# A gated attention and mixture-of-experts layer: the front of the attention planned anew, with sums of exps from a column of ones and gate scores from the attention

## The diff under test

The sums of exps no longer come from ScalarE's accumulator: v gets a ninth extra column, of ones, and the gate columns and that one are multiplied in a matmul of their own (`attend_gate`), for both batches. x times the gate weights (`x_gate`) is made for both batches, and batch 1's gate scores come from these; the products of step 12 and `gate_pair` go. Batch 1's first variance moves from VectorE to GpSimd, the mean of Wq from VectorE to ScalarE; the high parts of weights 0, 5 and 6 move from ScalarE to GpSimd. The passes over zeros between the attention's matmuls go. The lists of all engines are put in a new order; the down-projections' lag, `hid_done`, `high_done` and `spread_step` stay. The core of the diff:

```diff
+DS = DX + 1
+HIGH_BY_POOL = (0, 5, 6)
# sync
-            sp.dma_start(par_b[:], params_b).then_inc(s_par_b, 16)
# gpsimd
             power(0, 0, slice(0, T))
-            power(1, 1, slice(0, T))
+            w_high(0)
             w_low(0)
...
+            pool.wait_ge(s_stats1, T)
+            pool.tensor_tensor(out=part_gap[:], in0=stats[:, 1, :, 1], in1=stats[:, 1, :, 4], op=ALU.subtract).then_inc(s_var1, 1)
...
+            pool.tensor_tensor(out=rstd[:, 1], in0=var_eps[:, 1], in1=minus_half[:], op=ALU.pow).then_inc(s_rstd, 1)
+            power(1, 2, HALF_TILES[0])
+            pool.wait_ge(s_xn, T // 2)
+            w_low(1)
+            power(2, 2, HALF_TILES[1])
+            pool.wait_ge(s_xn, T)
+            w_low(2)
...
+            for h in range(3, 11):
+                if h in HIGH_BY_POOL:
+                    w_high(h)
                 w_low(h)
-            power(4, 3, slice(0, T))
+            power(3, 3, slice(0, T))
             w_low(11)
# scalar
-                act.activation(e_row[:, b, i], sim[:, b, i], ACT.Exp, bias=top[:, b, i:i + 1],
-                               accum_out=e_sum[:, b, i:i + 1]).then_inc(s_exp, 1)
+                act.activation(e_row[:, b, i], sim[:, b, i], ACT.Exp, bias=top[:, b, i:i + 1]).then_inc(s_exp, 1)
...
+            x_columns(1)
             w_high(1)
-            x_columns(1)
             act.wait_ge(s_xgps, 1)
...
-            for h in range(2, 5):
-                w_high(h)
+            w_high(2)
             x2_high(0, 0, HALF_COLS[0])
+            w_high(3)
+            w_high(4)
+            exps(1, 0, T + 1)
+            exps(1, 1, T + 1)
             x2_high(0, 1, HALF_COLS[1])
-            for i in range(T):
-                exps(1, i, T + 1 + i // 2)
+            exps(1, 2, T + 2)
+            exps(1, 3, T + 2)
             act.activation(table_load[:], minus_half[:], ACT.Silu)
-            exp_columns(1, 3, 0, T)
...
-                if s == 0:
+                if s == 1:
+                    exp_columns(1, 3, 0, T)
                     gap(0)
-                if 5 + s < HALVES:
+                if 7 <= 5 + s < HALVES:
                     w_high(5 + s)
# vector
+            def gate_scores(b):
+                part = sc_part if b == 0 else sc[:, 1]
+                chain(dve.tensor_tensor(part, ps_og[b][:, :, 0:E], e_inv[:, b].unsqueeze(2).broadcast_to([P, T, E]), ALU.mult))
+                dve.wait_ge(s_xg[b], 1)
+                dve.tensor_tensor(sc[:, b], part, xg[:, b], ALU.add).then_inc(s_sc[b], 1)
...
-            variances(1, all_tiles)
...
             all_noted()
+            normalise_half(0)
             part_stats(B, 2, x2[:, 0, 2])
-            normalise_half(0)
-            dve.wait_ge(s_xg, 1)
-            score_0(1)
-            score_0(0)
             part_stats(B, 3, x2[:, 0, 3])
...
                 if s == 3:
-                    dve.wait_ge(s_exp, 2 * T)
-                    inverses(1, all_tiles)
-                    dve.wait_ge(s_o, 4)
-                    all_noted()
+                    inverses(2, 1, all_tiles)
+                    gate_scores(1)
+                if s == 4:
+                    dve.wait_ge(s_o, 5)
                     residual_tile(1, 0)
                     residual_tile(1, 1)
-                if s == 4:
+                if s == 5:
                     residual_tile(1, 2)
                     residual_tile(1, 3)
                     all_noted()
                     part_stats(B + 1, 0, x2[:, 1, 0])
                     part_stats(B + 1, 1, x2[:, 1, 1])
-                if s == 5:
+                if s == 6:
                     part_stats(B + 1, 2, x2[:, 1, 2])
                     part_stats(B + 1, 3, x2[:, 1, 3])
                     variances(B + 1, all_tiles)
# tensor
+            def attend_gate(b, i):
+                return pe.matmul(ps_og[b][:, i], e_col[:, b, i * P:(i + 1) * P], v_row[:, b, D:DS], start=True, stop=True)
+
+            def x_gate(b, i):
+                return pe.matmul(ps_xg[b][:, i * E:(i + 1) * E], x_col[:, b, i * P:(i + 1) * P], gate_c, start=True, stop=True)
...
                 for part, ready in enumerate((s_h1, s_h2)):
+                    if s == 2 and part == 1:
+                        pe.wait_ge(s_xg[1], 1)
+                    if s == 4 and part == 1:
+                        prob_transposes(0)
...
-            x2_transpose(0, 2)
-            x2_transpose(0, 3).then_inc(s_x2t, 1)
             pe.wait_ge(s_xlo, 1)
             for part in range(2):
                 up_part(0, part, False, x2_lo, first, stop=True)
                 up_part(1, part, False, x2_lo, first, stop=True)
+            for i in range(2):
+                x_gate(1, i)
+            pe.wait_ge(s_top, T + 1)
+            score(1, 2)
+            score(1, 3).then_inc(s_sim, 1)
+            x2_transpose(0, 2)
+            x2_transpose(0, 3).then_inc(s_x2t, 1)
+            for i in range(2, T):
+                last = x_gate(1, i)
...
                     for i in range(T):
                         last = exp_transpose(1, i)
                     last.then_inc(s_et, 1)
+                if s == 3:
                     pe.wait_ge(s_ec, 4)
+                    for i in range(T):
+                        last = attend_gate(1, i)
+                    last.then_inc(s_og, 1)
+                if s == 4:
+                    pe.wait_ge(s_sc[1], 1)
                     for i in range(T):
                         last = attend(1, i)
                     last.then_inc(s_o, 1)
-                if s == 3:
-                    prob_transposes(0)
...
-                if s == 12:
-                    pe.wait_ge(s_xlo, 3)
-                    pe.wait_ge(s_gp, 2)
-                    gate_scores().then_inc(s_sc, 1)
```

More of the change, by code:

```diff
@@ L115, in build @@
         v_col = sb("v_col", [P, B * J])
-        v_row = sb("v_row", [J, B, DX])
-        xg = sb("xg", [P, T, E])
+        v_row = sb("v_row", [J, B, DS])
+        xg = sb("xg", [P, B, T, E])
         stats = sb("stats", [P, 2 * B, T, 6])
@@ L121, in build @@
         rstd = sb("rstd", [P, 2 * B, T])
+        part_sum = sb("part_sum", [P, T])
+        part_gap = sb("part_gap", [P, T])
         x_col = sb("x_col", [P, B, TOK])
@@ L165, in build @@
         ps_k, ps_a, ps_c, ps_v = H1[0], H1[1], H2[0], H2[1]
-        ps_vc, ps_g, ps_xg = H2[1], Y[1][:, 0:E], PB[1]
+        ps_vc, ps_g = H2[1], Y[1][:, 0:E]
+        ps_xg = [H2[0][:, 0:T * E], PB[1][:, 0:T * E]]
         ps_x = [PB[0], Y[1]]
         ps_sim = [[PB[1], Y[0], H1[0], H1[1]], [Y[1]] * T]
-        ps_e = [[PB[0], H1[0], PB[0], PB[0]], [Y[1]] * T]
-        ps_o = [[H1[1], H2[0], Y[0], H2[1]], [Y[1]] * T]
+        ps_e = [[PB[0], H2[0], PB[0], PB[0]], [Y[1]] * T]
+        ps_o = [[PB[1], H2[1], H1[0], H1[1]], [Y[1]] * T]
+        ps_og = [Y[b][:, 0:T * (DS - D)].rearrange("p (i n) -> p i n", n=DS - D) for b in range(B)]
         ps_x2 = [[PB[1], PB[1], PB[0], PB[0]], [Y[1]] * T]
-        ps_gate, ps_prob = Y[1], [Y[0], Y[1]]
+        ps_prob = [Y[0], Y[1]]
         room = [Y[b][:, 160:] for b in range(B)]
@@ L179, in build @@
         prob_0 = room[0][:, 192:224].rearrange("p (i e) -> p i e", e=E)
-        gap_0 = room[0][:, 224:228]
+        gap_0, gap_1 = [r[:, 224:228] for r in room]
+        sc_part = room[0][:, 256:288].rearrange("p (i e) -> p i e", e=E)
         ps_rest = H1[bank_of(STEPS - 2)]
@@ L194, in build @@
         s_scratch, s_spread = sem("probs_in_scratch"), [sem(f"probs_spread{q}") for q in range(E // 2)]
-        s_const, s_zeros, s_gates, s_gp = sem("pool_consts"), sem("zeros_ready"), sem("gates_ready"), sem("gate_pair_ready")
-        s_kps, s_k, s_wq = sem("k_psum"), sem("k_ready"), sem("wq_centred_ready")
+        s_const, s_zeros, s_gates, s_gp = sem("pool_consts"), sem("zeros_ready"), sem("gates_ready"), sem("half_gates_ready")
+        s_kps, s_k, s_wqs, s_wq = sem("k_psum"), sem("k_ready"), sem("wq_mean_ready"), sem("wq_centred_ready")
         s_aps, s_a, s_cps, s_c = sem("a_psum"), sem("a_ready"), sem("c_psum"), sem("c_ready")
@@ L200, in build @@
         s_centre, s_gps, s_g = sem("centre_ready"), sem("gate_psum"), sem("gate_ready")
-        s_xgps, s_xg, s_sc0 = sem("x_gate_psum"), sem("x_gate_ready"), sem("scores_ready0")
+        s_xgps, s_xg = sem("x_gate_psum"), [sem("x_gate_ready0"), sem("x_gate_ready1")]
+        s_stats1, s_var1 = sem("x_stats_ready1"), sem("x_variance_steps1")
+        s_og, s_inv, s_sc = sem("gate_attended_psum"), sem("inverse_sums_ready"), [sem("scores_ready0"), sem("scores_ready1")]
         s_chain = sem("vector_chain")
@@ L209, in build @@
         s_x2t, s_xhi, s_xlo = sem("x2_transposed_psum"), sem("x2_hi_ready"), sem("x2_lo_ready")
-        s_sc, s_diff, s_gap = sem("gate_scores_psum"), sem("score_gap_ready"), sem("gap_tanh_ready")
+        s_diff, s_gap = sem("score_gap_ready"), sem("gap_tanh_ready")
         s_p12 = sem("two_probs_ready")
@@ L218, in build @@
         s_y = sem("y_added")
-        s_whi, s_wlo = sem("w_hi_ready"), sem("w_lo_ready")
```

(149 more changed lines are left out.)

21 lines of the change are left out of this document (4 added, 17 removed).

## The computation

```python
# x (2, 512, 128), context (2, 77, 128), 8 experts of 256 hidden units, top 2 of 8
n = layernorm(x)
q, k, v = n @ Wq + bq, ctx @ Wk + bk, ctx @ Wv + bv
x = x + tanh(g_xattn) * (softmax(q @ k.T * 128**-0.5) @ v)
n = layernorm(x)
scores = n @ gate_w.T                      # (2, 512, 8)
probs = softmax over the two largest scores, 0 for the other experts
h1, h2 = split(n @ w12[e].T)               # every expert, 2 x 256
y = sum over e of probs[e] * ((silu(h1) * h2) @ w3[e].T)
x = x + tanh(g_ffn) * y
```

## Where the time went without the edit

| | |
|---|---|
| median of three executions | 96.62 us (96.52 to 96.65) |
| the profiled execution's own time, its span | 96.62 us, 94.8 us |
| busy share of the span: TensorE, VectorE, ScalarE, GpSimd | 93%, 68%, 69%, 68% |
| granted TensorE clock, mean | 0.997 |
| the chain that ended last, by engine | TensorE 72%, ScalarE 7%, VectorE 7%, DMA 5%, GpSimd 3% |
| mean of one glu product, one hid product (VectorE) | 0.69 us, 0.68 us |
| two residual tiles, two tiles of statistics of batch 1 (VectorE) | 0.61 us, 0.49 us |
| x times the gate weights, batch 0, 8 passes in the chain (TensorE) | 0.81 us |
| TensorE busy in 24 to 27, 27 to 30, 30 to 35, 35 to 40 us | 2.82, 3.00, 4.39, 5.00 us |

### Profiler output for the unedited kernel

The page is one execution under the profiler, slowest core; times in us unless marked ns, Lnnn a source line. Parts: engine busy times, 40 slices in busy tenths (PEclk is TensorE's granted clock), DMA queues, the critical chain, the costliest instruction groups (busy, mean ns, idle before and its releaser), DMA issues.

```text
span 94.8 us, 1499 instructions
## 1 busy us (share of the span) xinstructions
PE 87.9 (93%) x430; PEld 70.4 (74%) x430; DVE 64.3 (68%) x185; ACT 65.3 (69%) x144; POOL 64.1 (68%) x69
## 2 busy tenths in 40 slices
PE   5999997988999989999999999999999999999960
PEld 4586795957767557788888788888888888888950
DVE  2199778946899994649399752858966798776031
ACT  5166763699998799976477676298896969862210
POOL 6847372921994999999947576039798498997000
PEclk9999999999999999999999999999999999999998
DMA  1958991000000970000000001893000020000002
GB/s 35 252 220 244 417 425 79 7 0 0 0 0 10 263 290 0 0 0 0 7 0 0 0 3 52 304 404 135 0 0 7 0 111 3 0 0 0 0 27 83
DMA packets 2776, 8.01 MB, mean 84 GB/s; under 512 B 320, under 2 KB 960, under 8 KB 2768
## 3 DMA queue, kind: packets, MB, share of 16 engines
q1 hardware_dynamic: 2624, 7.77, 23.0%
q10 hardware_dynamic: 144, 0.15, 0.5%
HBM read 7.36 MB, written 0.56 MB: 83 GB/s over the span
## 4 chain that ended last, share of the span: by engine, by line
PE 72%; ACT 7%; DVE 7%; DMA 5%; POOL 3%; issue 2%; SPq 1%; ACTq 0%; DVEq 0%
PE H1a L753 10%; PE H2a L753 9%; PE H1b L753 9%; PE H2b L753 9%; DMA x_in<-x 5%; PE Ya L786 5%; PE Ya L790 4%; PE Ya L788 4%; PE Yb L786 3%; PE Yb L790 3%; PE Yb L788 3%; ACT w_hi L327 3%; DVE glu L559 2%; ACT silu L405 2%; DVE stats L471 2%
## 5 line engine op out<-in xcount | busy, mean ns | idle before, releaser
L287 POOL TENSOR_TENSOR hid_lo<-hid,hid_hi 128x512 fp32r<-128x512 f32 x31 | 39.6, 1298 | 10.8 <-ACT hid_hi L411 10.8
L411 ACT ACTIVATE hid_hi<-hid 128x512 fp32r<-128x512 f32 x32 | 19.4, 623 | 2.1 <-DVE hid L569 2.1
L281 POOL TENSOR_TENSOR w_lo<-w_raw,w_hi 128x384 fp32r<-128x384 f32 x16 | 16.0, 1017 | 5.3 <-ACT w_hi L327 4.4
L559 DVE TENSOR_TENSOR glu<-silu,H2a 128x512 f32<-128x512 f32 x16 | 11.0, 688 | 12.2 <-ACT silu L405 9.8
L405 ACT ACTIVATE silu<-H1b 128x512 f32<-128x512 f32 x15 | 8.9, 594 | 6.6 <-PE H1b L753 6.6
L559 DVE TENSOR_TENSOR glu<-silu,H2b 128x512 f32<-128x512 f32 x15 | 10.3, 686 | 4.6 <-ACT silu L405 3.8
L405 ACT ACTIVATE silu<-H1a 128x512 f32<-128x512 f32 x16 | 9.5, 591 | 4.5 <-PE H1a L753 4.4
L569 DVE TENSOR_TENSOR hid<-glu,PBa 128x512 f32<-128x512 f32 x16 | 10.9, 681 | 0.4 <-ACT PBa L367 0.3
L569 DVE TENSOR_TENSOR hid<-glu,PBb 128x512 f32<-128x512 f32 x16 | 10.6, 681 | 0.1
L276 POOL TENSOR_TENSOR rstd<-var_eps,minus_half 128x4 f32<-128x4 f32 (+1 forms) x5 | 4.5, 901 | 5.5 <-DVE var_eps L478 5.5
L327 ACT ACTIVATE w_hi<-w_raw 128x384 fp32r<-128x384 f32 x16 | 8.1, 516 | 0.0
(11 more groups left out here) (222 smaller groups left out, 210.2 us busy)
## 6 DMA issues: line engine op xcount, KB each, us to landing
spread_b<-scratch SPq DMA_DIRECT2D x5, 512.0 KB, 4.8
w_raw<-weights SPq DMA_DIRECT2D x3, 768.0 KB, 6.2
w_raw<-weights SPq DMA_DIRECT2D x2, 384.0 KB, 4.0
spread_b<-scratch SPq DMA_DIRECT2D x1, 768.0 KB, 5.7
x_in<-x SPq DMA_DIRECT2D x2, 256.0 KB, 3.8
out<-x_n SPq DMA_DIRECT2D x1, 256.0 KB, 2.0
out<-x_n SPq DMA_DIRECT2D x2, 128.0 KB, 1.7
par_a<-params_a ACTq DMA_DIRECT2D x1, 142.0 KB, 3.4
```

Of the source, the lines that this page charges most:

```text
L281: pool.tensor_tensor(out=w_lo[:, h], in0=w_raw[:, h], in1=w_hi[:, h], op=ALU.subtract).then_inc(s_wlo, 1)
L287: pool.tensor_tensor(out=hid_lo[:, s % RING], in0=hid[:, s % SHORT], in1=hid_hi[:, s % RING], op=ALU.subtract).then_inc(s_hlo, 1)
L411: act.activation(hid_hi[:, s % RING], hid[:, s % SHORT], ACT.Copy).then_inc(s_hhi, 1)
L559: dve.tensor_tensor(glu[:, s % RING], silu[:, s % SHORT], H2[bank_of(s)][:], ALU.mult).then_inc(s_glu, 1)
```

## A guess before measuring

It took TensorE to bound the kernel after the front; no gain up to the sixth up-projection, 1.9 us lost at the first down-projection and 1.0 saved behind it gave about 0.8 us slower: 97.3 us, range 95.6 to 98.4.

## Timing with the edit

The kernel now needs 5.2% more time.

The changed kernel takes 102.41 us in the median (101.42 to 103.43), the kernel before 96.57 us: 5.15% slower by the comparison, ratio 1.0515 with a 95% interval of 1.0478 to 1.0552. The executions of the changed kernel differ by how long TensorE's granted clock was low (mean 0.931 to 0.964); the ratio is that of the lower two, and the execution in the profile took 103.23 us.

A forecast was written before the change was run, and what follows sets the result against it.

The forecast's parts named there:

- The chain through GpSimd: Before the first down-projection: batch 1's rstd, a low half, first hidden low half; 1.9 us later, TensorE idle some 2.5 us.
- The sixth up-projection stays near 27.1 us: End of the front: no gain expected, as added gate products, scores and gate-column passes eat the earlier x2 and saved wait.
- the wait for the exps' columns: In the front's attention: a 0.68 us wait, expected to be eaten by TensorE's added gate passes.
- the first half of x2: In the front: rounded about 1 us sooner, as accumulator reads, two vector operations and the second batch's variance leave the way.
- The lost gate scores: Behind the first down-projection: gate scores at 44.15 to 44.96 us leave TensorE, saving 0.9 to 1.0 us with their neighbours.
- 1.9 - 1.0: The whole sum: first down-projection's delay less the saving from gate scores and their neighbours, given as about 0.8 us slower.

## Review

### Why the prediction was wrong

The forecast said slower, by 0.8 us, 97.3 us with 98.4 as the upper bound; it was 102.41 us. Two causes of about the same size made the change slow. The main one is the place that the prediction named: batch 1's statistics moved one expert step later, and with them the variance that GpSimd waits for ahead of the first hidden low half (the operand of the first down-projection). The kernel before with this one part of the change took 99.51 us, 3.0 more than without it, and the changed kernel, with GpSimd making that low half ahead of batch 1's rstd, the operation that waits for the variance, went from 5.15% to 1.79% above the kernel before, which is 3.2 us. The second was not in the prediction at all: TensorE's clock fell to 0.50 from 12.4 to 22.6 us, in the front. What the change took away there are four passes over zeros, matmuls between those of the attention whose result nothing reads. Taking them out of the kernel before brought a fall of the same length, from 10.8 to 21.0 us, and cost 3.1 us in three executions of four (99.65 in the median).

What made the forecast miss is the clock: its fall in the front, and the fall behind the wait. The sum put both at nothing.

- The chain through GpSimd: right, in mechanism and in size. The prediction moved the first down-projection 1.9 us later against the sixth up-projection and gave TensorE an idle time of some 2.5 us; it was 9.0 us behind it (30.99 to 39.96) where it had been 7.2, with 2.60 idle. With the part alone in the kernel before the down-projection came at 36.00 us; 36.2 was forecast.
- What follows a wait: missed. The sum counted the wait as its whole price. Behind it the clock fell to 0.50 for about 3.4 us, in the profiles of the changed kernel and of the kernel before with the late statistics. In the latter the down-projection, the next step and its down-projection took 4.19 us (36.00 to 40.19), against 3.21 before (34.29 to 37.50), and the three passes after that 1.10 for 0.69. So a move of 1.7 us became 3.0. The fall need not follow: in the profile of the changed kernel with the zeros put back the same wait of 2.60 us had none behind it.
- "The sixth up-projection stays near 27.1 us": the step that failed. The first rounded half of x2 did come sooner, at 13.93 us (14.59 before), but with the clock at 0.50 from 12.4 to 22.6 us the added gate products, the scores and the first up-projections ran at half rate, and the sixth up-projection started at 30.99. With the zeros put back, the same added passes and the clock low for 3.4 us instead of 10, it started at 28.77. The prediction took all durations from rows at clock 1.00, and of the passes that the change removes it looked only at the gate scores; it did not speak of the passes over zeros. As for the rest of that step, the wait for the exps' columns did go, and the first half of x2 came 0.66 us sooner for the 1 us that was expected.
- The lost gate scores: right, 0.8 us measured over the two steps around them (5.03 to 4.20) for 0.9 to 1.0.
- The rest of the expert work was taken to run at its old rate. It took 2.10 us a step for 2.06. The kernel before with 128 unused bytes ahead of the rounded x2, no instruction different, took 2.10 us a step too and 97.28 us, 0.7 more.
- The sum itself is a little off: 1.9 - 1.0 is 0.9 and not 0.8, and 97.3 is 0.7 above 96.62. That changes nothing in the outcome.

The three parts that were tried alone in the kernel before cost 3.0, 3.1 and 0.7 us; less the 0.8 of the gate scores that is 6.0, and the change cost 5.8. They need not add exactly, and that they come so near may be partly chance, as the length of the falls differs between executions. With the zeros put back and the hidden low half ahead, the changed kernel took 97.11 us, at a ratio of 1.0011 (0.9974 to 1.0049) to the kernel before. In that order the zeros matter: without them all six executions had a mean clock of 0.965 or less, with them one of ten. With the zeros put back alone it took 102.42 (100.00 to 103.81), no less than without them; in the execution that has a profile the clock still fell for 3.4 us. Why the new order needs more than these four passes to hold the clock is not settled.

### What to carry to other kernels

Matmuls that compute nothing may be what the clock of all the others rests on: before they go, look at the granted clock there, and price the stretch at the lower level as one of the cases. A wait of TensorE that grows to two or three microseconds is to be priced with and without a stretch at half rate behind it: of the three profiles here with a wait of 2.57 or 2.60 us, two show one. When an engine's list is put in a new order, follow each moved operation to the first one on another engine that stands behind it: here six small operations on VectorE held a GpSimd operation, and that one the engine that sets the end.

### What the runs showed of the hardware that was not expected

The place of operands in on-chip memory changed the rate of TensorE's passes here. With the rounded x2 and what lies behind it moved by 128 bytes per partition, nine passes of 512 columns took 2.10 us instead of 2.06 at a clock of 1.00, and the same holds after the change, whose buffers lie at those addresses. In the kernel before, passes that stream a low part were the shorter ones; after the change the passes of a group all take the same time (54 to 72 us before, then 60 to 78.5 after: count, then busy us and mean ns):

```profile
L786 PE MATMUL Ya<-hid_hi,w_hi 128*128 128x512 f32 x7 | 2.8, 394 | 0.0
L788 PE MATMUL Ya<-hid_lo,w_hi 128*128 128x512 f32 x7 | 2.7, 388 | 0.0
```

```profile
L814 PE MATMUL Ya<-hid_hi,w_hi 128*128 128x512 f32 x7 | 2.8, 394 | 0.0
L816 PE MATMUL Ya<-hid_lo,w_hi 128*128 128x512 f32 x7 | 2.8, 394 | 0.0
```

Which property of the addresses does it was not tried.

And the clock's fall is not the same in each execution: of four executions of the kernel before without its zeros three took 99.56 to 99.83 us with a mean clock of 0.948, and one 96.44 with 1.000. With its zeros, five of 26 executions had a mean of 0.982 and took 97.07 to 97.42 us, where the others took 96.29 to 96.90.
